# Moving the second scores of a batch pair behind the first values, with two projections of the next group pulled forward, in a gated cross-attention and ternary feed-forward kernel

## Chip, cores and metric

One core of a Trainium2 chip. The metric is the device time of one execution, in microseconds (us); the number compared is the median over several runs. Five engines work side by side and meet only through semaphores: TensorE (PE in the rows), VectorE (DVE), ScalarE (ACT), GpSimd (POOL) and SyncE (SP), whose queue starts the loads.

## What is computed

The reference is one Flamingo block on 16 batches of 112 rows, width 512, with 375 context keys per batch:

```python
def _L0_xattn_ref(x, mask, k_cache, v_cache, wq, wk, wv, wo):
    q = jnp.einsum('bsd,ed->bse', x, wq)
    k_new = jnp.einsum('bsd,ed->bse', x, wk)
    v_new = jnp.einsum('bsd,ed->bse', x, wv)
    k = jnp.concatenate([k_cache, k_new], axis=1)
    v = jnp.concatenate([v_cache, v_new], axis=1)
    scores = jnp.einsum('bqd,bkd->bqk', q, k) * scale
    attn = jax.nn.softmax(scores, axis=-1)
    out = jnp.einsum('bqk,bkd->bqd', attn, v)
    return jnp.einsum('bqd,ed->bqe', out, wo)
...
x = x + jnp.tanh(g_xattn[0]) * _L0_xattn_ref(_layernorm(x, axis=-1), ..., ctx_2048, ctx_2048, wq, wk, wv, wo)
x = x + jnp.tanh(g_ffn[0]) * _L0_ffn_ref(_layernorm(x, axis=-1), w1, w2, w3)   # silu(x w1) * (x w3), then w2
```

In the feed-forward part the weights are rounded to -1, 0 or 1 times their mean magnitude, and the activations to 8 bits.

## The kernel before, in words

The first half of the kernel is attention, and the change lies there. Each fp32 operand is split into a high and a low part, and each product is made in three passes (high by high, high by low, low by high), so one product over a width of 512 is 12 matmuls of 448 to 512 columns. ScalarE copies the high part out of a PSUM bank, VectorE subtracts it to get the low part, and TensorE may use the result when both are there. GpSimd splits the context keys (kT) and values (vv).

A pair (g, u) is batch 2g + u; g runs from 0 to 7. Two values of g make a super-step s: `even(s)` works on g = 2s, and `odd(s)` (`odd_short(1)`, `odd_last(3)` in two of them) on g = 2s + 1. Each of the four engine programs has its own `even` and `odd`, written out by hand, so the order on each engine is what the code says. In TensorE's program:

- `qk(s, j)`, j = 0 to 7: the projections of q (j < 4) and k (j from 4 on) of a super-step, all four batches at once, alternating between two banks;
- `v(k)`: the value projection of a tile of 128 rows; four of them a super-step or three, in the banks R_BANK[0] and R_BANK[1] by turns;
- `scores(g, u)`, then on VectorE `rowmaxima`, on ScalarE `exp`, and back on TensorE `transpose_p(g, u)` into one bank, `pt` on ScalarE and VectorE, and `values(g, u)`; ScalarE's `o` and `store_o` write the result;
- `transpose_x(n, u)`: the normalised rows of the next pair, into R_BANK[u]; `x_hi` and `x_lo` split them into xT.

transpose_x(n, 1) in the two places of the change carries this wait, with n = 3 and k = 4, or n = 7 and k = 11; v_lo counts the parts of v that VectorE has split, and R_BANK[1] holds the last tile of v until then:

```python
k = tiles_read(n)
pe.wait_ge(v_lo, 2 * k if n % 4 == 1 or u == 1 else 2 * k - 2)
```

Beside this the feed-forward weights are prepared, in 24 chunks through one buffer (`ffn_raw`, the tile wbuf). Chunks 0 to 11 come for their magnitudes (VectorE's `magnitudes`), then all 12 again to be rounded and signed by ScalarE:

```python
def load_w(n):      # SyncE
    if n > 0:
        eng.wait_ge(w_used, n)
```

`round_w(k)` waits for chunk 12 + k, `sign_w(k)` writes the ternary weights and counts w_used, and only then SyncE issues the next load. SyncE's queue is strictly in order, so what is written behind a waiting `load_w` waits too. In ScalarE's program `odd(2, (2,))` holds round_w(2) and sign_w(2); the list of projections behind it holds round_w and sign_w of 3 and 4, and `even(3, (5, 6))` the next two.

Of the kernel before, what the change touches and what calls it, by code (L numbers as in the profile page):

```python
# [32 lines left out]
def flamingo_kernel(nc, x, ctxT, ctx, g_xattn, g_ffn, wqT, wkT, wvT, woT, wffn, out, o_dram):  # L33
# [14 lines left out]
    with keep:  # L48
# [179 lines left out]
        def tiles_read(n):  # L228
            s = (n - 2) // 2
            return TILES * (s // 2) + (((2, 4), (6, 7))[s % 2][n % 2])  # L230

        def has_more(n, u):
            return u == 0 and n % 4 == 2
# [13 lines left out]
        def four(bank, n):  # L247
            return bank[:, 0:4 * n].rearrange("p (c t) -> p c t", c=4)
# [292 lines left out]
        def _(act):  # L541
# [13 lines left out]
            def x_hi(n, u):  # L555
                act.wait_ge(t_mm[u], n + 1)
                if n >= 2:
                    act.wait_ge(v_mm, tiles_read(n))
                if has_more(n, u):
                    nc.scalar.copy(xT[HI][:, :, MORE], four(R_BANK[u], TQ)[:, :, 0:4 * (P - TQ)]).then_inc(xT_hi, 1)  # L560
                nc.scalar.copy(xT[HI][:, :, cols(n, u)], four(R_BANK[u], TQ)).then_inc(xT_hi, 1)
# [5 lines left out]
            def qk(s, j):  # L567
                act.wait_ge(qk_mm[j % 2], 4 * s + j // 2 + 1)
                bank = Q_BANK[j % 2]
                if j < 4:  # L570
                    if j == 0:
                        for u in range(2):
                            act.wait_ge(s_mm[u], 2 * s)
                    nc.scalar.copy(qT[HI][:, j, :], bank[:, 0:4 * TQ]).then_inc(qk_hi[j % 2], 1)
                else:
                    if j == 4 and s > 0:
                        for u in range(2):
                            act.wait_ge(kn_ok[u], s)
                    nc.scalar.copy(kN[:, j - 4, :], bank[:, 2 * TQ:4 * TQ]).then_inc(kn_in, 1)
                    nc.scalar.copy(kT[HI][:, :, j - 4, KC:KEYS],  # L580
                                   bank[:, 0:2 * TQ].rearrange("p (u t) -> p u t", u=2)).then_inc(qk_hi[j % 2], 1)
# [21 lines left out]
            def pt(g, u):  # L603
                act.wait_ge(pt_mm[u], g + 1)
                if g + u > 0:
                    act.wait_ge(av_mm[1 - u], g + u)
                nc.scalar.copy(pT[HI][:, :], PT_BANK[:, 0:4 * TQ]).then_inc(pt_hi, 1)

            def o(g, u):
                act.wait_ge(av_mm[u], g + 1)  # L610
                act.wait_ge(inv_ok, 2 * g + u + 1)
                if g > 0:
                    act.wait_ge(o_out[u], 16 * g)
                nc.scalar.activation(ob[:, u, :], AV_BANK[0:TQ, :], ACT.Copy, scale=rowinv[:, u:u + 1]).then_inc(o_ok[u], 1)
# [18 lines left out]
            def store_o(g, u):  # L633
                act.wait_ge(o_ok[u], g + 1)
                act.dma_start(o_b[2 * g + u, :, :], ob[:, u, :]).then_inc(o_out[u], 16)
# [36 lines left out]
            def odd(s, ks=()):  # L672
                g = 2 * s + 1
                exp(g, 0)
                store_o(g - 1, 1)
                normalise(g + 2, 0)
                normalise(g + 2, 1)
                v(first_tile(s) + 3)
                pt(g, 0)
                if ks:  # L680
                    round_w(ks[0])
                x_hi(g + 2, 0)
                x_hi(g + 2, 1)
                exp(g, 1)
                o(g, 0)
                pt(g, 1)
                if ks:
                    sign_w(ks[0])
                store_o(g, 0)
                qk(s + 1, 0)  # L690
                o(g, 1)
                store_o(g, 1)

# [74 lines left out]
                normalise(2, u)  # L768
            even(0)
            odd(0)  # L770
            qk(1, 1)
            std_of(4)
            for j in range(2, 8):
                qk(1, j)
                if j >= 6:
                    normalise(4, j - 6)
# [6 lines left out]
                    normalise(6, j - 6)  # L783
            even(2, (0, 1))
            odd(2, (2,))
            qk(3, 1)
            round_w(3)
            qk(3, 2)
            sign_w(3)
            for j in range(3, 6):  # L790
                qk(3, j)
            round_w(4)
            qk(3, 6)
            sign_w(4)
# [101 lines left out]
        def _(dve):  # L896
# [45 lines left out]
            def x_lo(n, u):  # L942
                dve.wait_ge(xT_hi, xT_hi_of(n, u))
                d = cols(n, u)
                if has_more(n, u):
                    V.tensor_tensor(xT[LO][:, :, MORE], four(R_BANK[u], TQ)[:, :, 0:4 * (P - TQ)], fr(xT[HI][:, :, MORE]), ALU.subtract)
                V.tensor_tensor(xT[LO][:, :, d], four(R_BANK[u], TQ), fr(xT[HI][:, :, d]), ALU.subtract).then_inc(xT_lo[u], 1)
# [16 lines left out]
            def qk(s, j):  # L964
                dve.wait_ge(qk_hi[j % 2], 4 * s + j // 2 + 1)
                bank = Q_BANK[j % 2]
                if j < 4:
                    V.tensor_tensor(qT[LO][:, j, :], bank[:, 0:4 * TQ], fr(qT[HI][:, j, :]), ALU.subtract).then_inc(qk_lo[j % 2], 1)
                else:
                    d = kT[LO][:, :, j - 4, KC:KEYS], kT[HI][:, :, j - 4, KC:KEYS]  # L970
                    V.tensor_tensor(d[0], bank[:, 0:2 * TQ].rearrange("p (u t) -> p u t", u=2), fr(d[1]),
                                    ALU.subtract).then_inc(qk_lo[j % 2], 1)
# [7 lines left out]
            def rowmaxima(g, u):  # L980
                dve.wait_ge(s_mm[u], g + 1)
                V.tensor_reduce(rowmax[:, u:u + 1], S_BANK[u][0:TQ, 0:KEYS], AX, ALU.max).then_inc(max_ok, 1)
                dve.wait_ge(max_ok, 2 * g + u + 1)
                dve.wait_ge(exp_ok[u], g)
                V.tensor_scalar(expbias[:, u:u + 1], rowmax[:, u:u + 1], -SCALE, None, ALU.mult).then_inc(bias_ok, 1)

            def pt(g, u):
                dve.wait_ge(pt_hi, 2 * g + u + 1)
                V.tensor_tensor(pT[LO][:, :], PT_BANK[:, 0:4 * TQ], fr(pT[HI][:, :]), ALU.subtract).then_inc(pt_lo[u], 1)
                dve.wait_ge(exp_ok[u], g + 1)  # L990
                if g > 0:
                    dve.wait_ge(o_ok[u], g)
                V.reciprocal(rowinv[:, u:u + 1], rowsum[:, u:u + 1]).then_inc(inv_ok, 1)

            def magnitudes(n):
                dve.wait_ge(w_in, 16 * n + 16)
                V.tensor_reduce(wabs[:, n:n + 1], wbuf[:, :], AX, ALU.add, apply_absolute_value=True).then_inc(w_used, 1)
# [35 lines left out]
            def odd(s, ws=()):  # L1033
                g = 2 * s + 1
                rowmaxima(g, 0)
                if ws:
                    magnitudes(ws[0])
                v(first_tile(s) + 3)
                pt(g, 0)
                rowmaxima(g, 1)  # L1040
                x_lo(g + 2, 0)
                x_lo(g + 2, 1)
                pt(g, 1)
                qk(s + 1, 0)
                if ws:
                    magnitudes(ws[1])

            def odd_short(s, ws):
                g = 2 * s + 1
# [41 lines left out]
            scale_shift(2)  # L1091
            even(0, (1, 2))
            odd(0, (3, 4))
            qk(1, 1)
            stats(4)
            qk(1, 2)
            scale_shift(4)
            qk(1, 3)
            qk(1, 4)
            magnitudes(5)  # L1100
            for j in range(5, 8):
# [17 lines left out]
                qk(2, j)  # L1119
            even(2)  # L1120
            odd(2)
            for j in range(1, 8):
                qk(3, j)
            even(3)
            odd_last(3)
# [185 lines left out]
        def _(pe):  # L1311
# [82 lines left out]
            def scores(g, u):  # L1394
                if g % 2 == 0:
                    for s in qk_lo:
                        pe.wait_ge(s, 2 * g + 4)
                else:
                    pe.wait_ge(kn_ok[u], g // 2 + 1)
                pe.wait_ge(k_split[u], g + 1)  # L1400
                if g > 0:
                    pe.wait_ge(exp_ok[u], g)
                products(S_BANK[u][0:TQ, 0:KPAD], [(qT[a][:, c, cols(g, u)], kT[b][:, u, c, :])
                                                   for c in range(DC) for a, b in PASSES]).then_inc(s_mm[u], 1)
# [55 lines left out]
            def odd(s):  # L1460
                g = 2 * s + 1
                scores(g, 0)
                v(first_tile(s) + 3)
                transpose_p(g, 0)
                scores(g, 1)
                transpose_x(g + 2, 0)
                transpose_x(g + 2, 1)
                values(g, 0)
                transpose_p(g, 1)
                qk(s + 1, 0)  # L1470
                values(g, 1)

            def odd_short(s):
# [47 lines left out]
                qk(0, j)  # L1521
            even(0)
            odd(0)
            for j in range(1, 8):
                qk(1, j)
            even(1)
            odd_short(1)
# [6 lines left out]
                qk(2, j)  # L1534
            even(2)
            odd(2)
            for j in range(1, 8):
                qk(3, j)
            even(3)
            odd_last(3)  # L1540
# [148 lines left out]
```

## Time and profile before

| | |
|---|---|
| median of 3 runs | 383.81 us (382.85 to 383.84) |
| the profiled execution | 383.31 us |
| its span, first to last instruction | 381.0 us |
| granted TensorE clock, mean | 1.000 |
| DMA | 71.23 MB, mean 187 GB/s |

The span is what the trace covers; the profiled execution's own time is 2.3 us longer. A row of the chain or of a timeline gives its start, its length and the engine; `[1.18 <-ACT prob L600]` at its end is the idle time just ahead of it and what ended that. Matmuls overlap in their pipeline, so rows of 12 of them are of more use than a single one. The line L1315 is the helper `products`, so all three-pass products have it; they are told apart by their tiles. L1411 is transpose_p, L1328 transpose_x, L1333 the matmuls that run before the first rows are there.

### The profile page before, as it was taken

The numbers are of one execution on the slowest core, as the hardware profiler recorded it, in microseconds if no ns is written. First come the engines' busy times: TensorE is split into PE (matmuls) and PEld (weight loads), VectorE is DVE, ScalarE is ACT, GpSimd is POOL, SyncE is SP. The second block draws the span as 40 slices with busy tenths as digits, with TensorE's granted clock in tenths as the row PEclk, the third lists the DMA queues.
The fourth block names the chain that finished last, engine by engine and source line by source line (L and its number), as shares of the span: only waits on it lengthen the run. The fifth ranks groups of instructions, "written<-read, shape, count | busy, mean of one in ns | idle before, by whom it ended". The sixth has DMA issues, their size and how long they took to land.

```text
span 381.0 us, 5775 instructions
## 1 busy us (share of the span) xinstructions
PE 371.4 (97%) x1892; PEld 275.7 (72%) x1903; DVE 235.1 (62%) x500; ACT 214.9 (56%) x346; POOL 212.2 (56%) x155
## 2 busy tenths in 40 slices
PE   6999998999999999999999999999999999999996
PEld 5898876898878898878997778788664444444454
DVE  5774646354763442634113625488899998989785
ACT  3545546335482428796557774585557654654653
POOL 4459999790699973699935791002222353352221
PEclk9999999999999999999999999999999999999999
DMA  6975687856487762765665687668124655546532
GB/s 205 347 244 186 228 298 232 257 192 232 144 285 244 231 245 83 230 230 176 236 241 199 215 292 268 210 214 268 28 41 78 82 100 125 95 99 95 124 94 84
DMA packets 44414, 71.23 MB, mean 187 GB/s; under 512 B 27364, under 2 KB 27620, under 8 KB 44132
## 3 DMA queue, kind: packets, MB, share of 16 engines
q1 hardware_dynamic: 42340, 67.22, 58.8%
q10 hardware_dynamic: 2048, 3.67, 2.7%
q8 instruction: 15, 0.25, 0.3%
q14 instruction: 11, 0.09, 0.1%
HBM read 57.38 MB, written 7.34 MB: 170 GB/s over the span
## 4 chain that ended last, share of the span: by engine, by line
PE 80%; DMA 6%; POOL 5%; DVE 4%; ACT 2%; issue 1%; SPq 1%; ACTq 0%; POOLq 0%
PE bank L1315 68%; PE bank L1588 7%; DMA wraw<-wvT 3%; DMA xb<-x 3%; POOL v_lo L487 2%; POOL kT_lo L471 2%; PE bank L1411 1%; PE bank L1430 1%; PE bank L1328 1%; POOL v_hi L485 1%; POOL kT_hi L469 1%; PE bank L1652 1%; DVE wv_lo L957 1%; ACT v_self_hi L590 1%; DVE v_self_lo L977 1%
## 5 line engine op out<-in xcount | busy, mean ns | idle before, releaser
L1315 PE MATMUL bank<-ffn_ternary,xqT 128*128 128x512 bf16 (+1 forms) x330 | 68.5, 361 | 0.3
L1315 PEld LDWEIGHTS bank<-ffn_ternary,xqT 128*128 128x128 bf16 x336 | 32.6, 98 | 35.2 <-issue 1.0
L487 POOL TENSOR_TENSOR v_lo<-vraw,v_hi 125x1536 fp32r<-125x1536 f32 x16 | 56.2, 3515 | 1.3
L517 POOL TENSOR_SCALAR hq<-hid 128x768 bf16<-128x768 f32 (+1 forms) x26 | 19.9, 780 | 58.3 <-ACT hid L821 58.3
L471 POOL TENSOR_TENSOR kT_lo<-kraw,kT_hi 128x1500 fp32r<-128x1500 f32 x16 | 51.1, 3196 | 1.3
L815 ACT ACTIVATE hid<-bank,xdq 128x512 f32<-128x512 f32 (+1 forms) x42 | 26.8, 647 | 38.9 <-PE bank L1315 38.4
L469 POOL TENSOR_SCALAR kT_hi<-kraw 128x1500 fp32r<-128x1500 f32 x16 | 23.2, 1452 | 28.7 <-PE bank L1315 24.8
L977 DVE TENSOR_TENSOR v_self_lo<-bank,v_self_hi 128x512 fp32r<-128x512 f32 (+6 forms) x28 | 17.9, 679 | 26.3 <-ACT v_self_hi L590 26.3
L485 POOL TENSOR_SCALAR v_hi<-vraw 125x1536 fp32r<-125x1536 f32 x16 | 23.8, 1488 | 17.8 <-PE bank L1315 8.1
L1588 PE MATMUL bank<-ffn_ternary_down,hqT 128*128 128x512 bf16 x138 | 32.2, 379 | 0.3
L506 POOL TENSOR_SCALAR xc<-xc,xmul 128x512 f32<-128x512 f32 x14 | 9.8, 696 | 40.3 <-DVE xmul L1171 40.3
L1177 DVE SCALAR_TENSOR_TENSOR hid<-bank,xdq,hid 128x512 f32<-128x512 f32 (+1 forms) x42 | 28.6, 700 | 5.3 <-ACT hid L815 4.7
L1315 PE MATMUL bank<-kT_hi,qT_hi 128*112 128x488 f32 x64 | 25.0, 391 | 0.0
L1588 PEld LDWEIGHTS bank<-ffn_ternary_down,hqT 128*128 128x128 bf16 x143 | 13.8, 98 | 15.2 <-issue 0.3
L1315 PE MATMUL bank<-kT_hi,qT_lo 128*112 128x488 f32 x64 | 24.6, 384 | 0.0
L1315 PE MATMUL bank<-kT_lo,qT_hi 128*112 128x488 f32 x64 | 24.5, 383 | 0.0
L1184 DVE TENSOR_REDUCE hamax<-hid 128x1 f32<-128x1024 f32 (+1 forms) x26 | 23.1, 887 | 1.8
L821 ACT ACTIVATE hid<-hid,magic,hmul 128x768 f32<-128x768 f32 (+1 forms) x26 | 23.8, 962 | 0.0
L1315 PE MATMUL bank<-xT_hi,wk_hi 128*128 128x448 f32 x64 | 23.5, 367 | 0.0
L1315 PE MATMUL bank<-xT_hi,wk_lo 128*128 128x448 f32 x64 | 23.4, 366 | 0.0
L1315 PE MATMUL bank<-xT_lo,wk_hi 128*128 128x448 f32 x64 | 23.4, 366 | 0.0
L1315 PE MATMUL bank<-wo_hi,xT_hi 128*128 128x512 f32 x56 | 23.3, 416 | 0.0
(173 smaller groups left out, 921.9 us busy)
## 6 DMA issues: line engine op xcount, KB each, us to landing
ffn_raw<-wffn SPq DMA_DIRECT2D x24, 704.0 KB, 5.3
vraw<-ctx SPq DMA_DIRECT2D x16, 768.0 KB, 4.5
kraw<-ctxT SPq DMA_DIRECT2D x16, 750.0 KB, 5.2
o_dram<-ob ACTq DMA_DIRECT2D x16, 224.0 KB, 4.2
ot<-o_dram SPq DMA_DIRECT2D x14, 256.0 KB, 3.1
x<-x SPq DMA_DIRECT2D x7, 512.0 KB, 4.9
out<-yb SPq DMA_DIRECT2D x13, 256.0 KB, 2.4
xb<-x SPq DMA_DIRECT2D x14, 224.0 KB, 5.2
```

The source lines that it names most:

```text
L469: eng.tensor_scalar(kT[HI][:, u, :, 0:KC], kraw[:, :, :], 1.0, 0.0, ALU.mult, ALU.add).then_inc(k_hi, 1)
L471: eng.tensor_tensor(kT[LO][:, u, :, 0:KC], kraw[:, :, :], fr(kT[HI][:, u, :, 0:KC]), ALU.subtract).then_inc(k_split[u], 1)
L485: eng.tensor_scalar(vv[HI][0:CK, u, :, :], vraw[0:CK, :, :], 1.0, 0.0, ALU.mult, ALU.add).then_inc(vc_hi, 1)
L487: eng.tensor_tensor(vv[LO][0:CK, u, :, :], vraw[0:CK, :, :], fr(vv[HI][0:CK, u, :, :]), ALU.subtract).then_inc(v_split[u], 1)
L517: eng.tensor_scalar(hq[:, u, a], hid[:, u, a], -MAGIC, 1.0, ALU.add, ALU.mult).then_inc(hq_ok[u], 1)
L815: nc.scalar.activation(hid[:, u, c:c + n], up_banks(i)[j][0][:, 0:n], ACT.Silu, scale=xdq[:, u, 0:1]).then_inc(silu_ok[u], 1)
L821: nc.scalar.activation(hid[:, u, a], hid[:, u, a], ACT.Identity, bias=magic[:, 0:1], scale=col["hmul"][:, u:u + 1]).then_inc(hr_ok[u], 1)
L977: V.tensor_tensor(vs[LO][0:n, b % 3, :], R_BANK[k % TILES % 2][0:n, :], fr(vs[HI][0:n, b % 3, :]), ALU.subtract).then_inc(v_lo, 1)
L1177: V.scalar_tensor_tensor(out=hid[:, u, a:a + n], in0=up_banks(i)[j][1][:, 0:n], scalar=xdq[:, u, 1:2], in1=hid[:, u, a:a + n], op0=ALU.mul ...
L1184: V.tensor_reduce(hamax[:, u, part:part + 1], hid[:, u, a], AX, ALU.max, apply_absolute_value=True).then_inc(hamax_ok[u], 1)
L1315: ins = nc.tensor.matmul(dst, a, b, start=(n == 0), stop=(n == len(pairs) - 1))
L1588: ins = nc.tensor.matmul(Y_BANK[u][:, :], hqT[:, u, c, :], w2q[:, c, :], start=(c == 0), stop=(c == FC - 1))
```

## The change

In `odd(s)`, used for s = 0 and s = 2, TensorE no longer does scores(g, 1) between transpose_p(g, 0) and the transposes of x. They come behind values(g, 0) and qk(s + 1, 0). qk(s + 1, 1) and qk(s + 1, 2), which stood behind the whole of odd, come in between: one behind the scores, one behind transpose_p(g, 1). The programs of ScalarE and VectorE are put in the matching order, and the lists of projections behind odd(0) and odd(2) begin at 3. SyncE and GpSimd keep their order.

```diff
@@ ScalarE, odd
                 pt(g, 0)
+                x_hi(g + 2, 0)
+                x_hi(g + 2, 1)
                 if ks:
                     round_w(ks[0])
-                x_hi(g + 2, 0)
-                x_hi(g + 2, 1)
+                o(g, 0)
+                qk(s + 1, 0)
                 exp(g, 1)
-                o(g, 0)
-                pt(g, 1)
+                store_o(g, 0)
                 if ks:
                     sign_w(ks[0])
-                store_o(g, 0)
-                qk(s + 1, 0)
+                pt(g, 1)
+                qk(s + 1, 1)
+                qk(s + 1, 2)
                 o(g, 1)
                 store_o(g, 1)
...
@@ ScalarE, the projections behind odd(0), and behind odd(2)
-            qk(1, 1)
             std_of(4)
-            for j in range(2, 8):
+            for j in range(3, 8):
...
             odd(2, (2,))
-            qk(3, 1)
+            qk(3, 3)
             round_w(3)
-            qk(3, 2)
+            qk(3, 4)
             sign_w(3)
-            for j in range(3, 6):
-                qk(3, j)
+            qk(3, 5)
             round_w(4)
             qk(3, 6)
             sign_w(4)
@@ VectorE, odd
                 pt(g, 0)
-                rowmaxima(g, 1)
                 x_lo(g + 2, 0)
                 x_lo(g + 2, 1)
+                rowmaxima(g, 1)
+                qk(s + 1, 0)
                 pt(g, 1)
-                qk(s + 1, 0)
+                qk(s + 1, 1)
                 if ws:
                     magnitudes(ws[1])
+                qk(s + 1, 2)
...
@@ TensorE, odd
                 transpose_p(g, 0)
-                scores(g, 1)
                 transpose_x(g + 2, 0)
                 transpose_x(g + 2, 1)
                 values(g, 0)
+                qk(s + 1, 0)
+                scores(g, 1)
+                qk(s + 1, 1)
                 transpose_p(g, 1)
-                qk(s + 1, 0)
+                qk(s + 1, 2)
                 values(g, 1)
...
-            for j in range(1, 8):
+            for j in range(3, 8):
                 qk(1, j)
```

The order on TensorE in odd(0), from transpose_p(1, 0) on. Only the first matmul of each product is shown, the one that carries its waits; 11 more of the same product follow each L1315 row. Before (kT by qT are scores, xb is transpose_x, v by pT are values, prob is transpose_p, xT by wq is a projection):

```order
L1411 MATMUL bank<-ident,prob 128x112 [waits pt_lo1,exp_ok0]
...
L1315 MATMUL bank<-kT_hi,qT_hi 112x488 [waits exp_ok1,k_split1,kn_ok1]
...
L1328 MATMUL bank<-ident,xb 128x112 [waits v_lo_ok,xn_ok0]
...
L1328 MATMUL bank<-ident,xb 128x112 [waits v_lo_ok,xn_ok1]
...
L1315 MATMUL bank<-v_hi,pT_hi 112x512 [waits v_split0,o_ok1,v_lo_ok,pt_lo0]
...
L1411 MATMUL bank<-ident,prob 128x112 [waits pt_lo0,exp_ok1]
```

And now:

```order
L1411 MATMUL bank<-ident,prob 128x112 [waits pt_lo1,exp_ok0]
...
L1328 MATMUL bank<-ident,xb 128x112 [waits v_lo_ok,xn_ok0]
...
L1328 MATMUL bank<-ident,xb 128x112 [waits v_lo_ok,xn_ok1]
...
L1315 MATMUL bank<-v_hi,pT_hi 112x512 [waits v_split0,o_ok1,v_lo_ok,pt_lo0]
...
L1315 MATMUL bank<-xT_hi,wq_hi 128x448 [waits qk_lo0,kn_in,xT_lo_ok1,xT_lo_ok0]
...
L1315 MATMUL bank<-kT_hi,qT_hi 112x488 [waits exp_ok1,k_split1,kn_ok1]
...
L1315 MATMUL bank<-xT_hi,wq_hi 128x448 [waits qk_lo1,kn_in,xT_lo_ok1,xT_lo_ok0]
...
L1411 MATMUL bank<-ident,prob 128x112 [waits pt_lo0,exp_ok1]
```

The scores moved from ahead of both transposes of x to behind the values and one projection; the transposes now follow those of the probabilities directly.

The order on ScalarE behind odd(2), in the list of projections, with its rounding (L626) and signing (L631) of weight chunks. Before, from qk(3, 1) on (L574 takes a projection of q; L579 and L580 one of k):

```order
L574 CAST qT_hi<-bank 128x448 [waits qk_mm1]
L626 ACTIVATE ffn_raw<-ffn_raw,magic,wscale 128x1408 [waits w_in]
L574 CAST qT_hi<-bank 128x448 [waits qk_mm0]
L631 ACTIVATE ffn_ternary<-ffn_raw,magic 128x1408 [waits wround_ok]
L574 CAST qT_hi<-bank 128x448 [waits qk_mm1]
L579 COPY k_new<-bank 128x224 [waits kn_ok1,kn_ok0,qk_mm0]
L580 CAST kT_hi<-bank 128x2x112
L579 COPY k_new<-bank 128x224 [waits qk_mm1]
L580 CAST kT_hi<-bank 128x2x112
L626 ACTIVATE ffn_raw<-ffn_raw,magic,wscale 128x1408 [waits w_in]
```

And now, from qk(3, 3) on:

```order
L574 CAST qT_hi<-bank 128x448 [waits qk_mm1]
L626 ACTIVATE ffn_raw<-ffn_raw,magic,wscale 128x1408 [waits w_in]
L579 COPY k_new<-bank 128x224 [waits kn_ok1,kn_ok0,qk_mm0]
L580 CAST kT_hi<-bank 128x2x112
L631 ACTIVATE ffn_ternary<-ffn_raw,magic 128x1408 [waits wround_ok]
L579 COPY k_new<-bank 128x224 [waits qk_mm1]
L580 CAST kT_hi<-bank 128x2x112
L626 ACTIVATE ffn_raw<-ffn_raw,magic,wscale 128x1408 [waits w_in]
```

Between sign_w(3) and round_w(4) there were the copies of three projections, and there are those of one.

## Rows read from the trace of the kernel before

**Rows 1.** The page, busy time of each engine, share of the span, instructions.
```profile
PE 371.4 (97%) x1892; PEld 275.7 (72%) x1903; DVE 235.1 (62%) x500; ACT 214.9 (56%) x346; POOL 212.2 (56%) x155
```

**Rows 2.** Waits of TensorE: who for whom, total us, times, longest.
```profile
PE bank L1333 <- POOL identb L462: 2.3, 1, 2.3
PE bank L1411 <- ACT prob L600: 1.2, 1, 1.2
```

**Rows 3.** The chain of work in odd(0): start, length, what.
```profile
59.45 0.60 PE bank L1411 x4
60.05 2.66 PE bank L1315 x12
...
63.21 0.57 PE bank L1328 x4
63.78 2.91 PE bank L1315 x12
...
67.08 30.64 PE bank L1315 x144
```

**Rows 4.** Timeline of ScalarE in odd(0).
```profile
59.29 1.51 ACT L552 ACTIVATE xb<-xb,shift,rstd 112x512 f32<-112x512 f32 x2
60.70 1.05 ACT L590 CAST v_self_hi<-bank 64x512 fp32r<-64x512 f32 x2
...
65.20 0.20 ACT L600 ACTIVATION_READ_ACCUMULATOR prob<-bank,expbias 112x1 f32 x1
```

**Rows 5.** Timeline of VectorE in odd(0).
```profile
61.78 1.28 DVE L977 TENSOR_TENSOR v_self_lo<-bank,v_self_hi 64x512 fp32r<-64x512 f32 x2 [1.83 <-ACT v_self_hi L590]
62.99 0.61 DVE L989 TENSOR_TENSOR pT_lo<-bank,pT_hi 128x448 fp32r<-128x448 f32 x1
```

**Rows 6.** Timeline of TensorE in odd(0), transpose_p(1, 1).
```profile
66.53 0.55 PE L1411 MATMUL bank<-ident,prob 112*128 112x112 f32 x4
```

**Rows 7.** The chain of work in odd(2), scores(5, 1) and the transposes.
```profile
169.63 2.86 PE bank L1315 x12
172.50 0.77 PE bank L1328 x8
```

**Rows 8.** Timeline of VectorE in odd(2).
```profile
170.70 1.28 DVE L977 TENSOR_TENSOR v_self_lo<-bank,v_self_hi 64x512 fp32r<-64x512 f32 x2 [3.35 <-ACT v_self_hi L590]
171.91 0.61 DVE L989 TENSOR_TENSOR pT_lo<-bank,pT_hi 128x448 fp32r<-128x448 f32 x1
```

**Rows 9.** Timeline of ScalarE behind odd(2).
```profile
191.52 0.35 ACT L579 COPY k_new<-bank 128x224 f32<-128x224 f32 x1 [1.92 <-PE bank L1315]
...
195.14 1.57 ACT L626 ACTIVATE ffn_raw<-ffn_raw,magic,wscale 128x1408 f32<-128x1408 f32 x1 [0.57 <-DMA ffn_raw<-wffn]
...
197.07 1.48 ACT L631 ACTIVATE ffn_ternary<-ffn_raw,magic 128x1408 bf16<-128x1408 f32 x1
198.87 0.35 ACT L579 COPY k_new<-bank 128x224 f32<-128x224 f32 x1 [0.32 <-PE bank L1315]
...
202.60 1.57 ACT L626 ACTIVATE ffn_raw<-ffn_raw,magic,wscale 128x1408 f32<-128x1408 f32 x1
...
224.56 1.57 ACT L626 ACTIVATE ffn_raw<-ffn_raw,magic,wscale 128x1408 f32<-128x1408 f32 x1 [0.53 <-DMA ffn_raw<-wffn]
```

**Rows 10.** Timeline of VectorE, the last projection of super-step 3.
```profile
199.50 0.39 DVE L971 TENSOR_TENSOR kT_lo<-bank,kT_hi 128x224 fp32r<-128x224 f32 x1 [1.89 <-ACT kT_hi L580]
```

**Rows 11.** Timeline of SyncE's queue, three loads of weight chunks.
```profile
189.65 0.43 SPq L289 DMA_DIRECT2D ffn_raw<-wffn  x1
...
198.57 0.33 SPq L289 DMA_DIRECT2D ffn_raw<-wffn  x1
...
218.59 0.43 SPq L289 DMA_DIRECT2D ffn_raw<-wffn  x1
```

**Rows 12.** Timeline of TensorE, the first matmul of scores(6, 0).
```profile
201.45 0.38 PE L1315 MATMUL bank<-kT_hi,qT_hi 128*112 128x488 f32 x1
```

**Rows 13.** Timeline of TensorE at the start of the kernel.
```profile
2.29 3.59 PE L1333 MATMUL bank<-identb 128*128 128x128 bf16 x32 [2.29 <-POOL identb L462]
...
7.68 0.61 PE L1333 MATMUL bank<-identb 128*128 128x128 bf16 x8
```

More of the change, by code:

```diff
@@ L1093, in _ @@
             odd(0, (3, 4))
-            qk(1, 1)
             stats(4)
-            qk(1, 2)
+            qk(1, 3)
             scale_shift(4)
-            qk(1, 3)
             qk(1, 4)
@@ L1523, in _ @@
             odd(0)
-            for j in range(1, 8):
+            for j in range(3, 8):
                 qk(1, j)
@@ L1536, in _ @@
             odd(2)
-            for j in range(1, 8):
+            for j in range(3, 8):
                 qk(3, j)
```

## The prediction

> **What bounds the kernel now.** I read the page first: TensorE is busy 371.4 us of a span of 381.0, every other engine at most 62% [rows 1]. So the question is only where TensorE waits. The view of waits is ordered by length. Its first entry, 2.3 us, is the start of the kernel; the second, 1.2 us, is the transposes of probabilities waiting for an exponential [rows 2]. Nothing behind it can absorb more. The chain of work confirms it: it enters TensorE at 59.45 us, with the transposes of the first probabilities in odd(0), and then stays on TensorE without a wait up to 97.7 us (67.08 + 30.64) [rows 3]. Behind 59.45 there is thus nothing in odd(0) that a new order could save: an order can only keep TensorE full, or open a hole. Then I read ScalarE and VectorE beside that stretch, for the times at which each operand gets ready, and the same for odd(2).
>
> **Term A, odd(0).** The change takes scores(1, 1) out from between transpose_p(1, 0) and the transposes of x. The scores are 12 matmuls, 2.66 us [rows 3]. What do the transposes wait for? transpose_x(3, 0) needs the first normalised row, on ScalarE from 59.29 to 60.80 for both [rows 4]. transpose_x(3, 1) writes the bank in which v(3) left its product, so it needs both parts of v(3) subtracted by VectorE (v_lo at 8). ScalarE copies v(3) only behind the normalisations, at 60.70 [rows 4], and VectorE subtracts from 61.78 to 63.06 [rows 5]. In the chain of before this is visible: the second four transposes start at 63.21, not when the scores end at 62.71 [rows 3]. None of this moves: the diff leaves the order of ScalarE up to pt(1, 0) and of VectorE up to pt(1, 0) alone. So in the new order transpose_x(3, 1) starts at 63.21 as well and values(1, 0) at 63.78 as well, which needs P's low half, ready at 63.60 [rows 5]. Between about 60.5 and 63.2 TensorE stands. The scores are still to be done: **+2.66 us**.
>
> Is the rest of odd(0) free of new waits? From 63.78, with 2.8 us for values and 2.45 for a projection (2.91 and a twelfth of 30.64 us for 144 matmuls are the same prices to 0.1) [rows 3]: values to 66.5, qk(1, 0) to 69.0, scores(1, 1) to 71.6, qk(1, 1) to 74.1, transpose_p(1, 1), qk(1, 2), values(1, 1) from 76.9. x_hi and x_lo of the last rows are done by about 65. ScalarE holds qk(1, 0) until scores(1, 1) end, because qT is overwritten, then does the exponentials, ready about 73.9 and wanted at 74.1. pT is split by 76 and wanted at 76.9. The one thing pushed back beyond that is the magnitude sum that frees ffn_raw (72 to 78 us). Behind it in SyncE's queue the load of v for group 2 goes out 2 us late, but GpSimd has nothing urgent before the next scores free kT, so I cost it at nothing; without that cover it would be 2 us. Bounds of A: 2.6 to 2.8.
>
> **Term B, odd(2).** The same hole with other slack. Scores(5, 1) take 169.63 to 172.50 and the transposes 0.77 more, so values(5, 0) start at 173.27 [rows 7]. VectorE ends v(10) at 171.98 and P's low half at 172.52 [rows 8]. In the new order transpose_x(7, 1) can start at about 172.1 and, with the 0.57 of the row in odd(0) [rows 3], values(5, 0) at 172.65. That is 0.6 earlier than before, against 2.7 of scores still owed: **+2.1 us** (1.9 to 2.3).
>
> **Term C, the ternary weights behind odd(2).** This one is not on TensorE's list, and it is a collision that the move itself sets up. ScalarE rounds and signs weight chunks through one buffer: sign_w(k) frees it, SyncE loads the next, round_w(k+1) waits for it. The change moves qk(3, 1) and qk(3, 2) up past the rounding calls, so sign_w(3) now stands behind qk(3, 4), and round_w(4) stands behind qk(3, 5), one projection later instead of three. On the clock of before, with B's 2.1 added (A shifts everything here alike): the copies of qk(3, 4) start at 191.52 + 2.1 = 193.6 and take 0.6, sign_w(3) 1.5 [rows 9], so it ends at 195.7. In the trace of before the load went out at 189.65 [rows 11] and was rounded at 195.14, after 0.57 of waiting for it [rows 9]: 5.5 us. Now: 195.7 + 5.5 = 201.2. From there to the last low half of k: before, from 195.14 to 199.89 [rows 9, 10], of which 0.32 was waiting for TensorE [rows 9], so 4.4. All projections are split at 205.6. Scores(6, 0) need that; they began at 201.45 [rows 12], and would now at 203.6. **+2.1 us**. The unknown is the load. The next one was there in at most 4.0 (198.57 to 202.60), another took 6.0 (218.59 to 224.56) [rows 9, 11]; so C is 0.5 to 2.5. I take 5.5: it is the same transfer, and again a load of k stands just ahead of it in SyncE's queue.
>
> **Term D.** sign_w(4) now ends about 204.6, and load and round_w(5) stand ahead of the exponential of scores(6, 0). With the 4.0 us of that very load before, TensorE's transposes and the exponential get ready together, at 211.1. **+0.2**, 0 to 1.5 if this load takes 5.5 too.
>
> **The sum.** 2.7 + 2.1 + 2.1 + 0.2 = 7.1 us. The profiled execution took 383.31 us, with a span of 381.0; it lies 0.5 under the median 383.81 of the three shown. 383.31 + 7.1 = 390.4, on the scale of the median 390.9; I say 390.6. Behind this TensorE has no wait over 1.2 us [rows 2], so next to nothing gives it back. With all bounds low the sum is 5.0 us (388.5 on the same scale), with all high 9.1 (392.6).
>
> **The clock.** The hole in odd(0) is the longest that TensorE would have: with the 1.2 us before the transposes [rows 2] there are no products between 58.3 and 63.8 us, only 12 transposes. The profile's clock column reads 1.00 throughout, also at the start. But there 32 matmuls of 128 columns took 3.59 us, 112 ns each, after 2.29 us of idling, and 8 of the same kind from 7.68 took 0.61, at most 76 ns each [rows 13]; 128 columns at 1.2 GHz are 107 ns. So the low level lasted at least 3.6 us and at most 5.4. One fall costs half of that, 1.8 to 2.7. The Trainium skill, TensorE: Matmul & The Clock Gate, in Why this matters for your kernels, says that a long enough pause between bursts of matmuls puts the array back to the half clock. By that rule the time would be 392.9; by the clock of the waits of up to 1.2 us in this trace, where the products behind keep their pace, 390.6.
>
> **The rivals.**
> 1. Clock falls in one of the holes: 390.6 + 2.3 = 392.9, in both 395.2. For: the length of the hole and the start of the kernel. Against: transposes lie inside it, and no pause in the trace of before behind 7.7 us did it. 25%.
> 2. The weight load is in time (C and D nothing): 383.5 + 4.8 = 388.3. For: the load has landed in 4.0 us. Against: even then C is 0.5. 14%.
> 3. It is not slower. The mechanism would be the second softmax: if transpose_p(1, 1) stood waiting for exp(1, 1), the new order, which puts a projection between scores and transposes, would save it. Against: the exponential ends at 65.40 [rows 4] and the transposes start at 66.53, right behind the products [rows 6]; it decides only from an exponential later by the 1.1 of slack plus the 4.8 of A and B. Then about 383.5. 4%.
> 4. The change does more harm than I see, say the late load of v in odd(0) reaching values(2, 1): 2 us more, 392.6. 5%.
>
> My own case has 52%, its own range 388.5 to 392.6. The range that leaves no more than 2 in 10 out reaches down to rival 2 and up into rival 1: 387.5 to 394.0. A measurement of this kernel can tell about 0.3% (1.2 us) from no change. Rival 3 is split evenly between faster and no change, and 1% of my own errors goes to no change: faster 0.02, same 0.03, slower 0.95.
>
> **What would show it.** A: TensorE idle 2.5 to 2.8 us ahead of the second four transposes of x near 63.2, released by v_self_lo on VectorE, and the longest wait in the list. B: the same near 174.8, about 2.2 long. C: an idle of 4 us on ScalarE ahead of a rounding, released by the load of ffn_raw, and TensorE waiting about 2 us for kT_lo ahead of scores(6, 0). The clock: matmuls of 512 columns more than 0.3 us apart behind the first hole. I am wrong if transpose_x(3, 1) starts before 62 us, if TensorE shows other waits above 1 us, or if the two holes are there and the span grows by less than 4.

## The result, and the profile after

The changed kernel takes 393.02 us (median of 6 runs, 391.46 to 395.42) against 383.46 (6 runs): ratio 1.0272, 95% interval 1.0252 to 1.0293, 9.6 us slower. The profiled execution took 392.75 us, with a span of 390.5 against 381.0.

TensorE's waits in the kernel after, longest first (who for whom, total us, times, longest):

```profile
PE bank L1328 <- DVE v_self_lo L977: 4.4, 3, 2.1
PE bank L1315 <- issue: 3.1, 1, 3.1
PE bank L1333 <- POOL identb L462: 2.3, 1, 2.3
```

They answer to [rows 2]: two waits of 2.1 us and one of 3.1 are new, and the 1.2 us for an exponential is gone in this execution (`queue_reordered` below has 1.05 of it again). The timeline of TensorE in odd(0), odd(2) and at scores(6, 0) shows them in place (start, length, and in brackets the idle time ahead):

```profile
58.87 0.55 PE L1328 MATMUL bank<-ident,xb 112*128 112x112 f32 x4
61.53 0.58 PE L1328 MATMUL bank<-ident,xb 112*128 112x112 f32 x4 [2.12 <-DVE v_self_lo L977]
...
170.48 0.55 PE L1328 MATMUL bank<-ident,xb 112*128 112x112 f32 x4
173.13 0.98 PE L1328 MATMUL bank<-ident,xb 112*128 112x112 f32 x4 [2.11 <-DVE v_self_lo L977]
...
209.42 0.45 PE L1315 MATMUL bank<-kT_hi,qT_hi 128*112 128x488 f32 x1 [3.06 <-issue]
```

In both holes the first four transposes of x run, and the second four stand until VectorE has split v's tile. The third wait, before at 201.45 without any [rows 12], is put down to "issue", which names no releaser; scores(6, 0) wait in the code for the last low half of k, and VectorE's row of it ends just ahead:

```profile
208.93 0.39 DVE L971 TENSOR_TENSOR kT_lo<-bank,kT_hi 128x224 fp32r<-128x224 f32 x1 [1.46 <-ACT kT_hi L580]
```

And the clock. Four windows of 1 us behind the hole of odd(2) (the window and its length, busy us and count for PE, PEld, DVE, ACT and POOL, then the granted clock, DMA share, GB/s):

```profile
173.00:174.00 1.00, 0.87 (x5) 0.90 (x6) 1.00 (x3) 0.00 (x0) 1.00 (x1) 0.57 0.28 114
174.00:175.00 1.00, 1.00 (x4) 0.75 (x4) 0.40 (x2) 0.85 (x2) 1.00 (x1) 0.50 0.00 0
175.00:176.00 1.00, 1.00 (x3) 0.68 (x3) 0.34 (x1) 1.00 (x1) 1.00 (x2) 0.50 0.00 0
176.00:177.00 1.00, 1.00 (x5) 0.71 (x4) 0.00 (x0) 0.14 (x1) 0.92 (x1) 0.72 0.83 92
```

The column was at 1.00 in the whole profile of the kernel before. Here it stands at 0.50, the 1.2 GHz level, with three or four matmuls a microsecond instead of five or more. What is lost is 0.43 + 0.50 + 0.50 + 0.28 = 1.7 us. The same happens in the windows from 210 to 215, behind the wait of 3.1, and costs 1.6 in the chain of work. It does not happen behind the hole of odd(0) in this execution.

Three rows of the chain of work after, to lay against the chain of before (start, length):

```profile
111.32 0.96 PE bank L1328 x8
...
209.42 7.22 PE bank L1315 x24
216.64 0.39 PE bank L1411 x4
```

And two rows of the chain of before, for the same transposes of x and of p(6, 0):

```profile
110.31 0.96 PE bank L1328 x8
...
207.06 0.39 PE bank L1411 x4
```

The span grew like this. The transposes of x in odd_short(1) start at 111.32 instead of 110.31, so odd(0) cost 1.0 us in this pair of executions. Scores(6, 0) start at 209.42 instead of 201.45, so odd(2) and what lies behind it cost 7.0: 3.1 of waiting, 1.7 of clock, and the 2.2 that are left are put down to the hole. From there to transpose_p(6, 0) it is 7.22 instead of 5.6: 1.6 of clock. From there to the end both run alike. Sum: 1.0 + 2.2 + 1.7 + 3.1 + 1.6 = 9.6. The 1.0 is a chance of this pair: the hole's 2.1 us, less the 1.2 us for an exponential that only the execution of before had.

The late weight load, on three engines. ScalarE's timeline, with sign_w(2), sign_w(3) and round_w(4):

```profile
184.98 1.47 ACT L631 ACTIVATE ffn_ternary<-ffn_raw,magic 128x1408 bf16<-128x1408 f32 x1
...
196.73 1.48 ACT L631 ACTIVATE ffn_ternary<-ffn_raw,magic 128x1408 bf16<-128x1408 f32 x1
...
205.01 1.56 ACT L626 ACTIVATE ffn_raw<-ffn_raw,magic,wscale 128x1408 f32<-128x1408 f32 x1 [5.71 <-DMA ffn_raw<-wffn]
```

SyncE's queue, the loads of chunk 15 and of k for (6, 1), then of k for (7, 0) and of chunk 16:

```profile
186.47 0.33 SPq L289 DMA_DIRECT2D ffn_raw<-wffn  x1
186.84 1.06 SPq L279 DMA_DIRECT2D kraw<-ctxT  x1
...
199.19 0.33 SPq L279 DMA_DIRECT2D kraw<-ctxT  x1
199.56 0.43 SPq L289 DMA_DIRECT2D ffn_raw<-wffn  x1
```

GpSimd, the split of k for (6, 1):

```profile
194.50 1.44 POOL L469 TENSOR_SCALAR kT_hi<-kraw 128x1500 fp32r<-128x1500 f32 x1 [9.31 <-DMA kraw<-ctxT]
196.03 3.13 POOL L471 TENSOR_TENSOR kT_lo<-kraw,kT_hi 128x1500 fp32r<-128x1500 f32 x1
```

sign_w(3) ends at 198.21, but chunk 16 goes out only at 199.56. What it waited for is in front of it in SyncE's queue: the load of k for pair (7, 0), which waits for GpSimd's split of k for (6, 1), done at 199.16. That k landed at 194.4 because its own load stood behind the load of chunk 15, which waited for sign_w(2) until 186.45.

### The profile page after: what moved, and what is told of

Its sections match the earlier page's. It is cut to its first block, busy times and chain, and to the rows that moved or that the text cites. A ratio compares the mean times of both kernels' runs of the same rounds, so it can differ in the third digit from the quotient of the medians.

```text
span 390.5 us, 5775 instructions
## 1 busy us (share of the span) xinstructions
PE 374.9 (96%) x1892; PEld 278.1 (71%) x1903; DVE 235.2 (60%) x500; ACT 214.6 (55%) x346; POOL 211.9 (54%) x155
## 4 chain that ended last, share of the span: by engine, by line
PE 82%; DMA 6%; DVE 4%; ACT 4%; issue 2%; POOL 1%; SPq 0%; ACTq 0%; POOLq 0%
PE bank L1315 70%; PE bank L1590 7%; DMA kraw<-ctxT 2%; DMA ob<-x 2%; PE bank L1328 2%; DMA ffn_raw<-wffn 1%; PE bank L1430 1%; PE bank L1411 1%; DVE v_self_lo L977 1%; POOL kT_lo L471 1%; DMA xb<-x 1%; PE bank L1654 1%; ACT v_self_hi L590 1%; DVE rowmax L982 1%; ACT xb L552 1%
## 5 line engine op out<-in xcount | busy, mean ns | idle before, releaser
L1315 PE MATMUL bank<-ffn_ternary,xqT 128*128 128x512 bf16 (+1 forms) x330 | 68.5, 361 | 0.3
L1315 PEld LDWEIGHTS bank<-ffn_ternary,xqT 128*128 128x128 bf16 x336 | 32.7, 98 | 35.2 <-issue 1.0
L1315 PE MATMUL bank<-kT_hi,qT_hi 128*112 128x488 f32 x64 | 25.4, 396 | 3.1 <-issue 3.1
L982 DVE TENSOR_REDUCE rowmax<-bank 112x1 f32<-112x487 f32 x16 | 10.6, 663 | 27.1 <-PE bank L1315 26.9
L1315 PE MATMUL bank<-kT_hi,qT_lo 128*112 128x488 f32 x64 | 25.1, 393 | 0.0
L1315 PE MATMUL bank<-kT_lo,qT_hi 128*112 128x488 f32 x64 | 25.0, 390 | 0.0
L626 ACT ACTIVATE ffn_raw<-ffn_raw,magic,wscale 128x1408 f32<-128x1408 f32 x12 | 18.8, 1565 | 10.1 <-DMA ffn_raw<-wffn 10.1
L614 ACT ACTIVATE ob<-bank,rowinv 112x512 f32<-112x512 f32 x16 | 11.0, 687 | 23.3 <-PE bank L1315 23.3
L1315 PE MATMUL bank<-xT_hi,wk_hi 128*128 128x448 f32 x64 | 23.5, 368 | 0.0
```

The lines of the kernel that those rows point to most:

```text
L1315: ins = nc.tensor.matmul(dst, a, b, start=(n == 0), stop=(n == len(pairs) - 1))
```

## Experiments

Every ratio is to the kernel before, on the same chip in the same rounds, with its 95% interval; a cost in us is the ratio's distance from 1 (or from another ratio) times 383. Where a kernel's granted clock is told, it is that of each timed run. A fall of the clock that costs 1.7 us shows as a mean of 0.995 or 0.996, a loss twice as large as 0.991, three times as large as 0.987. Line numbers differ by a line or two between the kernels.

### One place at a time

`odd0_only`: TensorE, ScalarE and VectorE keep the old odd for s = 2, here called odd_b, and the old list behind it.

```diff
-            odd(2, (2,))
+            odd_b(2, (2,))
```

> Only odd(0) has the new order; odd(2) and the lists behind it are as before. Theory (three separate costs: a hole in each of the two places, the late weight load behind odd(2), and a clock fall in two of them): TensorE waits 2.1 to 2.8 us for v_self_lo near 62 us, the clock stays at 1.00, the time is 384.5 to 386.2, ratio 1.003 to 1.007. Rival (the hole in odd(0) only takes over waiting that was there for the rows of x, so it costs nothing): 383.5, ratio within 1.001. Rival (the holes of both places are needed for the clock falls, or odd(0) sets the later ones off): over 387.

Measured: 385.31 us, ratio 1.0068 (1.0042 to 1.0094). TensorE waits 2.18 us for v_self_lo ahead of the second transposes. But the clock did not stay up: the runs at 1.00 took 383.76, 383.78 and 385.31, those with a fall 385.08 to 387.36, and the profiled one was of these (windows, columns as above):

```profile
64.00:65.00 1.00, 1.00 (x5) 0.70 (x4) 0.62 (x1) 0.02 (x1) 1.00 (x1) 0.55 1.06 348
65.00:66.00 1.00, 1.00 (x4) 0.75 (x3) 0.00 (x0) 0.00 (x0) 0.81 (x2) 0.50 0.84 205
66.00:67.00 1.00, 1.00 (x3) 0.71 (x3) 0.00 (x0) 0.00 (x0) 1.00 (x1) 0.50 0.97 195
```

So a hole brings the clock down in some executions and not in others: here in 4 of 7. Of the three runs without a fall, two are 1.2 us over the 382.54 of before and one is 2.8 over. With 1.7 us taken off each run with a fall, the seven lie 0.8 to 3.1 us over it, 2.1 in the mean.

`odd2_only`: the mirror image, the kernel before with the changed odd (odd_b) and its list for s = 2 only.

```diff
-            odd(2, (2,))
+            odd_b(2, (2,))
```

> Only odd(2) has the new order, odd(0) is as before. Theory: everything but the hole in odd(0): 2.1 for the hole, 1.8 for the fall of the clock behind it, 3.1 for the weight load, 1.6 for the fall behind that, 8.6 us together, so 392.0, 391 to 393 (ratio 1.020 to 1.025). Rival (the later waits come from odd(0)): under 388.

Measured: 389.80 us, 1.0195 (1.0171 to 1.0220), 7.5 us, less than the 8.6 expected. Its profile has both waits, 2.11 and 3.11 us, and one fall, behind the hole; behind the wait for k the clock stayed at 1.00. By their mean clocks five of the six runs have one fall and one has two. The expectation had counted both as certain.

### The late weight load

`signs_early`: the changed kernel with the signing in ScalarE's idle time.

```diff
                 if ks:
                     round_w(ks[0])
+                    sign_w(ks[0])
                 o(g, 0)
                 qk(s + 1, 0)
                 exp(g, 1)
                 store_o(g, 0)
-                if ks:
-                    sign_w(ks[0])
...
-            qk(3, 3)
             round_w(3)
-            qk(3, 4)
+            qk(3, 3)
             sign_w(3)
+            qk(3, 4)
```

> The changed kernel, with ScalarE's sign_w(2) directly behind round_w(2), and round_w(3) and sign_w(3) one projection earlier, in its idle time; nothing else moves. Theory (the wait ahead of scores(6, 0) is the chain sign_w(2), load of weights, load of k behind it in SyncE's queue, GpSimd, next load): the 3.1 us wait and the 1.6 of slow clock behind it go, so 4 to 5 us less than the change, 388 to 389 (ratio 1.012 to 1.015). Rival (TensorE waits there for something else of the new order, and the rounding just shares its time): 392 to 393, as the change. Rival (the clock falls there because of the hole of odd(2), not of this wait): the wait goes, 1.6 us of slow clock stay somewhere, 390.

Measured: 390.23 us, 1.0185 (1.0165 to 1.0204), 3.3 us less than the change against the kernel before of each. That is less than the 4 to 5 expected. TensorE has no wait over 0.2 us at scores(6, 0), and no fall there. But the two holes that are left brought the clock down twice in four of five runs; the profile has a fall behind each. The wait was the weights' and nothing else's.

`weights_late`: the kernel before, with only the signing late.

```diff
-                if ks:
-                    sign_w(ks[0])
                 store_o(g, 0)
                 qk(s + 1, 0)
+                if ks:
+                    sign_w(ks[0])
...
             qk(3, 1)
-            round_w(3)
             qk(3, 2)
+            qk(3, 3)
+            round_w(3)
+            qk(3, 4)
             sign_w(3)
-            for j in range(3, 6):
-                qk(3, j)
+            qk(3, 5)
```

> The kernel before on TensorE and VectorE; only ScalarE's sign_w(2) stands behind qk(3, 0) and round_w(3) and sign_w(3) around qk(3, 4), as the change leaves them. Theory: without any hole on TensorE, scores(6, 0) wait 2 to 3 us for the last low half of k, 2.5 to 4.5 with a fall of the clock behind it, so 386 to 388 (ratio 1.006 to 1.012). Rival (the wait needs the new order of TensorE too): 383.5, ratio within 1.002.

Measured: 385.96 us, 1.0089 (1.0059 to 1.0118), 3.4 us. TensorE runs the old order without a hole, and its timeline has a wait of 2.61 at scores(6, 0):

```profile
202.76 0.72 PE L1316 MATMUL bank<-kT_hi,qT_hi 128*112 128x488 f32 x1 [2.61 <-issue]
```

Its three runs at 1.00 took 384.42 to 384.61, 2 us over before; the five with a fall 385.78 to 388.93.

`queue_reordered`: which of the two holds chunk 16, the signing or the queue?

```diff
-            load_w(15)
             load_k(6, 1)
             load_v(6, 1)
+            load_w(15)
```

> The changed kernel; only SyncE's order changes: the load of weight chunk 15, which waits for sign_w(2), stands behind the loads of k and v of pair (6, 1) instead of ahead of them. Theory (in the change, the late signing holds the load of k for pair (6, 1), GpSimd's split and so the load of k for group 7 and chunk 16 behind it): chunk 16 then goes out right behind sign_w(3), 1.3 us earlier, and the wait ahead of scores(6, 0) falls from 3.1 to about 1.8; 1.3 us less than the change or somewhat more if a clock fall goes too, ratio 1.021 to 1.025. Rival (only sign_w(3) sets chunk 16, as the prediction had it): wait and time as in the change, 3.1 us, 1.025 to 1.030.

Measured: 390.93 us, 1.0186 (1.0151 to 1.0221), 3.3 us less than the change, more than expected. ScalarE's sign_w(3) ends at 203.05, and SyncE issues right behind it; chunk 16 is rounded 4.05 us after its issue instead of 5.45. k's load no longer stands just ahead of it; that this is the reason was not tried. SyncE's queue, ScalarE's timeline and TensorE's, one row each:

```profile
203.07 0.33 SPq L289 DMA_DIRECT2D ffn_raw<-wffn  x1
```

```profile
207.12 1.56 ACT L626 ACTIVATE ffn_raw<-ffn_raw,magic,wscale 128x1408 f32<-128x1408 f32 x1 [3.00 <-DMA ffn_raw<-wffn]
```

```profile
211.54 0.45 PE L1315 MATMUL bank<-kT_hi,qT_hi 128*112 128x488 f32 x1 [0.35 <-issue]
```

With the signing as late as in the change, the wait falls from 3.06 to 0.35. It took both, late signing and the load of k behind it in the queue. (The profiled run, 393.29, has two falls, behind the two holes; the first, in the windows from 62 to 70, lost 3.4 us, twice as much as any other profiled fall, so a mean of 0.987 need not be three falls. Both end before sign_w(3) and don't touch the wait.)

This execution also answers for odd(0). Its rows of x came as late as in the profile of before, and the transposes stand where the prediction put them (p's at 59.45, x's at 63.21):

```profile
59.46 0.60 PE L1411 MATMUL bank<-ident,prob 112*128 112x112 f32 x4 [1.05 <-ACT prob L600]
...
63.22 0.98 PE L1328 MATMUL bank<-ident,xb 112*128 112x112 f32 x4 [2.46 <-DVE v_self_lo L977]
```

### The clock

`hole_filled`: 30 matmuls of identity by identity in each hole. The added wait is for the bank that they write.

```diff
                 transpose_x(g + 2, 0)
+                pe.wait_ge(o_ok[1], g)
+                keep_clock(30)
                 transpose_x(g + 2, 1)
```

> The changed kernel, with 30 matmuls of identity by identity (128 columns) in both holes, between the transposes of x; their result is written over. They wait for nothing that is late, and fit into the hole (30 at 56 ns are 1.7 us of some 2.1 to 2.5). Theory (a pause of products lets the clock fall, 1.6 to 1.8 us each time): no fall behind either hole, a mean of one fall instead of two or three, so 1.7 to 3.4 us less than the change, ratio 1.018 to 1.023. Rival (the fall has nothing to do with the pause, or the fill delays the transposes): 1.025 to 1.030.

Measured: 389.47 us, 1.0191 (1.0159 to 1.0224), 3.1 us less than the change, with work added. The granted clock was 1.00, or 0.999, in four of six runs and 0.996 in two. The unfilled wait at scores(6, 0) is still there (1.8 us in the profile) and may have caused those; neither of the two was profiled.

`early_filled`: the diffs of signs_early and hole_filled together.

> Signs early and holes filled together: what is left is the missing cover of the two holes alone. Theory: clock 1.00 everywhere, two waits of TensorE for v_self_lo (short in the list, as the fill runs in them), 4.5 to 5 us over the kernel before, ratio 1.011 to 1.014. Rival (the holes' net cost is mostly the clock): ratio under 1.008.

Measured: 386.70 us, 1.0109 (1.0085 to 1.0132), 4.2 us, a little under the 4.5 to 5 expected. All four runs at a clock of 1.00. The hole in odd(0) in its timeline of TensorE:

```profile
58.36 0.56 PE L1327 MATMUL bank<-ident,xb 112*128 112x112 f32 x4
58.76 1.84 PE L1332 MATMUL bank<-identb 128*128 128x128 bf16 x30
61.38 0.57 PE L1327 MATMUL bank<-ident,xb 112*128 112x112 f32 x4 [0.78 <-DVE v_self_lo L976]
```

The second transposes still wait for v: the fill delays nothing. 4.2 us is what two holes cost without the clock and without the late weights. Against signs_early it is 2.9 less, for the two falls that most of its runs had.

### The scores back in their place

`scores_back_early`: signs_early, and on TensorE one step undone.

```diff
                 transpose_p(g, 0)
+                scores(g, 1)
                 transpose_x(g + 2, 0)
                 transpose_x(g + 2, 1)
                 values(g, 0)
                 qk(s + 1, 0)
-                scores(g, 1)
                 qk(s + 1, 1)
```

> Signs early, and scores(g, 1) back ahead of the transposes of x on TensorE; qk(s + 1, 1) and qk(s + 1, 2) stay moved up and ScalarE and VectorE keep the new order. Theory (the holes are all due to the scores' place, and moving two projections up costs and brings nothing): ratio 0.998 to 1.002, no wait over 1.3 us. Rival (the new order of ScalarE or VectorE costs by itself): 1.004 and more, with waits for pT_lo or an exponential.

Measured: 382.68 us, 1.0002 (0.9990 to 1.0014), and once more 382.56, 0.9993 (0.9978 to 1.0009):

> The same kernel as scores_back_early once more, as the neighbour of one_first_again: ratio 0.999 to 1.001.

Moving two projections up, with ScalarE and VectorE in the new order, costs nothing and brings nothing. The place of the scores is the whole of the two holes. TensorE's waits show one of the old order that [rows 2] don't have:

```profile
PE bank L1314 <- POOL kT_lo L477: 0.5, 1, 0.5
```

That is scores(1, 1) waiting for GpSimd's low half of k. The other profiles of experiments with the old order in odd(0) have it as well: 0.26 (scores_back_early_again), 0.39 (weights_late), 0.68 (odd2_only) and 0.80 (scores_back).

`scores_back`: the same step undone, the signing left late.

> As scores_back_early, but with the signing where the change has it. Theory: only the late weight load is left, as in the kernel before with late signing, 2.5 to 3.1 us of waiting ahead of scores(6, 0) and a fall of the clock in some executions: ratio 1.007 to 1.012. Rival (without the holes TensorE reaches scores(6, 0) no earlier relative to the load): 1.000 to 1.003.

Measured: 385.51 us, 1.0079 (1.0053 to 1.0106), 3.0 us, with 2.3 us of waiting at scores(6, 0): the weights alone again, as in weights_late.

`one_first` and `one_first_again`: scores_back_early, with only the first four transposes ahead of the scores.

```diff
                 transpose_p(g, 0)
+                transpose_x(g + 2, 0)
                 scores(g, 1)
-                transpose_x(g + 2, 0)
                 transpose_x(g + 2, 1)
```

> As scores_back_early, with transpose_x(g + 2, 0) ahead of scores(g, 1) and transpose_x(g + 2, 1) behind them. Theory (in the old order scores(1, 1) wait 0.4 to 0.8 us for GpSimd's low half of k in most executions, and the first four transposes, 0.4 us, have nothing to wait for by then): 0.2 to 0.5 us less than the kernel before, ratio 0.9985 to 0.9997, the wait for kT_lo under 0.4. Rival (the row of x is not there that early): no difference from scores_back_early, 1.000 to 1.002.

> The same kernel as one_first once more, beside scores_back_early on the same chip. If 0.9969 was a property of the kernel: 0.996 to 0.999 again, and under scores_back_early by 0.4 to 0.9 us. If it was the scatter of the runs of the kernel before: 0.999 to 1.001, and within 0.3 us of scores_back_early.

Measured: 382.29 us, 0.9969 (0.9951 to 0.9986), and again 382.48, 0.9986 (0.9971 to 1.0000), 0.1 us under scores_back_early beside it. The wait for kT_lo is gone from the list in the first profile, but in the second it is 0.26, as much as in scores_back_early_again beside it. The first ratio lies below the 0.9985 expected, but in that set three of the 17 runs of the kernel before had a fall of the clock (0.996, 384.6 to 384.7). The second interval leaves room for a gain of up to 1.1 us; none is shown.

## Why the prediction was right, and where not

The forecast was slower by 7.1 us, 390.6, range 387.5 to 394.0; it is 9.6, 393.02. The direction and the places are right. My own case, 388.5 to 392.6 with no fall of the clock, does not hold the time; rival 1, with 25%, gave 392.9. That this is within 0.2 of the time is in part luck: in the pair of profiles A cost 1.7 less than its term, C 1.0 more, and the clock fell twice, 3.3 instead of 2.3.

**Term A, 2.7, measured about 2, from 0.8 to 3.1 in single runs.** The mechanism is right: 2.12 us of idling between the two groups of transposes, released by v_self_lo, in the changed kernel. The step that failed is "None of this moves", taken as a time for every execution. When v's low half is ready depends on when the rows of x come. In the profiled execution of the change they came earlier, and transpose_x(3, 1) starts at 61.53, before 62, which I had named as a sign that I am wrong. In the profile of queue_reordered they came as late as in the one I read from, and it starts at 63.22, as predicted. I also left out a wait of the old order. I had it that nothing behind 59.45 could be saved, from the one profile I had, in which the rows of x came late, TensorE waited 1.2 us for the exponential, and the wait for GpSimd was hidden behind it. In five other profiles scores(1, 1) wait 0.3 to 0.8 us for kT_lo. The new order puts the scores some 7 us later and has no such wait, so with early rows the price is nearer to 2.1 less 0.3 to 0.8. The seven runs of odd0_only say 2.1 in the mean without the clock, and early_filled leaves 2.0 for A. Which of its single runs had late rows isn't known, so the spread between them is not explained. The rest of odd(0) had no new wait, as worked out, and the late load of v (rival 4) did not show.

**Term B, 2.1, measured 2.2,** as what is left in the chain when the wait and the clock are taken off; the idling itself is 2.11. A and B together, isolated in early_filled, are 4.2 (3.3 to 5.0 by the interval), against 4.8 predicted.

**Term C, 2.1, measured 3.1** of waiting. In the time it is 2.0 us in the runs of weights_late at full clock, and 3.0 to 3.4, falls of the clock included, in the ratios where it was taken out or put in alone. That the weights come late was right, and so was the test for it, a long idle on ScalarE ahead of a rounding. The step that failed is the one that lets the load go out as soon as sign_w(3) ends (195.7 + 5.5 = 201.2): chunk 16 was held 1.35 us longer by the queue, as queue_reordered showed, through a second late signing, sign_w(2), that I had not priced at all. The load itself took 5.45, as I had taken it. The prediction looked only at the nearest signing, and treated the load of k as a neighbour of the transfer, when it was a gate.

**Term D, 0.2:** no wait. The transposes of p(6, 0) run right behind the products.

**The clock, 0 in my case, 3.3 in the profile.** I gave it a quarter of the chance. By the timed runs it is nearly certain that one of three pauses brings it down: all six runs of the changed kernel show it, 0.995 once, 0.991 three times and 0.987 twice, that is one, two and three times the loss of one fall. The price, 1.8 to 2.7 from the start of the kernel, is 1.6 to 1.7. I expected it at the hole of odd(0) first; the profiled execution has it behind the other two, and odd0_only shows that it can be there as well. The Trainium skill, TensorE: Matmul & The Clock Gate, in Why this matters for your kernels, says a long enough pause between bursts of matmuls puts the array back to the half clock. The traces agree: the clock fell to 0.50 behind pauses of 2.11 and 3.06 us. The filled holes show that the pause is the cause: a fall in all five runs of signs_early, and in none of the four of early_filled. My argument against it was that no pause of before did it. That rested on one profile, with pauses of up to 1.2 us behind the start. Even the kernel before shows 0.996 in 3 of the 71 runs taken beside the experiments, so it is not quite free of falls; none of the three was profiled.

## What to carry to other kernels

Before a product is moved away from between two others, ask what the next instruction waits for: if the wait ends at the same time as before, the product was free where it stood, and up to its whole length is the price of the move. A late release of a buffer costs through everything behind it in an in-order queue, so follow the queue, not only the transfer. And a pause of some 2 us on a busy TensorE has to be priced with the clock behind it.

## What the hardware showed

A wait of 2.1 to 2.5 us on TensorE, with four transposes on either side of it, was followed by the lower level in about half of the executions with the hole of odd(0) alone (4 of 7 in odd0_only). In odd2_only, which has the 3.1 us wait as well, all six runs had at least one fall. Eight of the nine profiled falls cost 1.6 to 1.7 us each, with 3 to 4 us spent at or near 0.50; one, in queue_reordered, cost 3.4. Waits of 2.3 to 2.6 us with products on either side brought it down in 5 of 8 runs of weights_late and 2 of 6 of scores_back. 30 matmuls of 128 columns, 1.84 us, in the same holes kept the granted clock at 1.00 in every run of early_filled, and made the kernel 2.9 us faster without doing anything for the result. What decides between two executions of one kernel was not tried.
